# Selective scan and feed-forward of the second layer as one pipeline over pairs of tiles

**Profiler page.** One profiled execution on the slowest core, in us unless ns is written; L12 is line 12 of the kernel. 1 busy time (PEld: TensorE's weight loads), 2 busy tenths in 40 slices (PEclk: granted clock), 3 DMA queues, 4 the chain that ended last, 5 costly groups with the idle time before them and its releaser, 6 DMA issues.

```text
span 760.3 us, 11778 instructions
## 1 busy us (share of the span) xinstructions
PE 663.7 (87%) x3616; PEld 502.9 (66%) x3616; DVE 386.0 (51%) x1059; ACT 255.0 (34%) x617; POOL 67.5 (9%) x84
## 2 busy tenths in 40 slices
PE   4687787899899998799999999999787888878998
PEld 2354454465788986477577577577466776767886
DVE  2467656443311213367267168169286969792221
ACT  1263452713111110243333333243171727352210
POOL 1001011004001003100000002000002111110000
PEclk9999989989999999899999999999986968788999
DMA  9906298901298851514304303300000000000000
GB/s 263 318 17 176 74 338 315 267 7 56 85 348 295 301 192 56 190 69 123 87 0 113 95 0 104 104 1 2 0 1 0 0 0 0 0 0 1 14 14 28
DMA packets 54009, 77.08 MB, mean 101 GB/s; under 512 B 5173, under 2 KB 42646, under 8 KB 53982
## 3 DMA queue, kind: packets, MB, share of 16 engines
q1 hardware_dynamic: 52446, 72.54, 30.9%
q0 software_dynamic: 1536, 4.20, 1.6%
HBM read 68.57 MB, written 8.16 MB: 101 GB/s over the span
## 4 chain that ended last, share of the span: by engine, by line
PE 73%; DVE 8%; issue 7%; ACT 6%; DMA 3%; POOL 1%; SPq 0%; DVEq 0%; POOLq 0%; ACTq 0%
PE ps L1429 65%; DMA big<-expert_in 2%; PE ps L1726 2%; PE ps L1442 2%; PE ps L1743 2%; PE ps L1831 1%; POOL big L621 1%; DVE big L1383 1%; DVE big L433 1%; DVE big L1361 1%; ACT big L859 1%; ACT L732 1%; DMA big<-in_consts 1%; ACT big L717 1%; DVE big L1239 1%
## 5 line engine op out<-in xcount | busy, mean ns | idle before, releaser
L1429 PE MATMUL ps<-big 128*128 128x256 f32 (+13 forms) x3120 | 610.6, 367 | 43.0 <-DVE big L1378 7.8
L1429 PEld LDWEIGHTS ps<-big 128*128 128x128 f32 (+5 forms) x3120 | 443.6, 186 | 175.5 <-issue 77.6
L442 POOL TENSOR_TENSOR big<-big 128x2 f32<-128x2 f32 x28 | 19.9, 710 | 404.3 <-DVE big L426 400.4
L808 ACT ACTIVATE big<-ps,big 128x257 f32<-128x257 f32 x64 | 30.5, 476 | 74.3 <-DVE big L1244 43.7
L1145 DVE TENSOR_TENSOR big<-big,ps 128x512 f32<-128x512 f32 x16 | 11.0, 689 | 68.5 <-ACT big L774 68.5
L1442 PE MATMUL ps<-big 128*128 128x128 f32 x80 | 16.1, 346 | 29.3 <-DVE big L433 21.4
L1239 DVE TENSOR_REDUCE big<-ps 128x1 f32<-128x257 f32 x64 | 27.1, 423 | 20.6 <-PE ps L1429 20.6
L1442 PEld LDWEIGHTS ps<-big 128*128 128x128 f32 x80 | 11.3, 171 | 35.5 <-DVE big L433 17.2
L672 ACT COPY big<-ps 128x512 f32<-128x512 f32 x20 | 11.7, 586 | 67.4 <-PE ps L1442 67.4
L1218 DVE TENSOR_SCALAR big<-ps 64x256 f32<-64x256 f32 x32 | 13.4, 417 | 39.8 <-ACT big L801 39.8
L1312 DVE SCALAR_TENSOR_TENSOR big<-big 128x256 f32<-128x256 f32 x72 | 29.5, 478 | 1.5 <-ACT big L839 1.5
(11 more groups left out here) (171 smaller groups left out, 524.1 us busy)
## 6 DMA issues: line engine op xcount, KB each, us to landing
big<-in_e_gu SPq DMA_DIRECT2D x16, 1024.0 KB, 8.5
big<-in_ctx_N SPq DMA_DIRECT2D x16, 768.0 KB
big<-in_ctx_T SPq DMA_DIRECT2D x16, 514.0 KB
big<-in_e_dn SPq DMA_DIRECT2D x16, 512.0 KB, 9.6
big<-in_ctx_T SPq DMA_DIRECT2D x16, 257.0 KB
big<-in_ctx_last SPq DMA_DIRECT2D x8, 384.0 KB
expert_in<-big SPq DMA_DIRECT2D x1, 2944.0 KB, 19.2
big<-expert_in SPq DMA_DIRECT2D x16, 128.0 KB, 6.4
```

Of the source, the lines that this page charges most:

```text
L808: nc.scalar.activation(pr3[s % 4], bank[s % 2][:, 0:KEYS], ACT.Exp, bias=nmx3[:, s % 4:s % 4 + 1], accum_out=sm3[:, s % 4:s % 4 + 1]).then ...
L1429: return nc.tensor.matmul(o, l, r, start=first, stop=last)
```

**Starting point.**

- median of 3 runs: 764.86 us (762.51, 764.86, 769.45)
- profiled execution, first to last instruction: 760.3 us
- scan, four pairs: 547.5 to 691 us
- feed-forward, four pairs: 691.5 to 757.6 us
- last store: up to the end, 760.3 us

**Task.**

```python
def _mamba2(u, ...):                     # u = layernorm(layernorm(x)) * ln_w + ln_b
    z, xBC, dt = split(u @ in_proj_w.T)  # 512, 768, 8 columns
    xBC = silu(causal_conv4(xBC) + conv_b)
    x, Bm, Cm = split(xBC)               # 512 (8 heads of 64), 128, 128
    dt = softplus(dt + dt_bias); A = -exp(A_log)
    def step(h, inputs):
        h = h * exp(dtk * A) + dtk * xk * Bk
        return h, sum(h * Ck)
    y = (ys + Dp * x) * silu(z)
    y = y * rsqrt(mean(y * y) + eps) * norm_w
    return y @ out_proj_w.T
```

**Modification.** Scan and feed-forward become one sequence of five turns, written out without loops. Turn i does the scan of pair p = i and, between its steps, the output projection and the feed-forward of pair q = i - 1. The order of each engine in a turn is in PIPELINE: a step with `<` belongs to the pair before, one with `>` to the next. `Turns` gives each of these steps its semaphore value.

In the scan itself:

- The two norms need one set of statistics: the second's variance follows from the first's, and one power of four columns gives both. The inner norm's part in the residual is made by ScalarE in place (xr0, xr1). The norm's weight and bias are applied by ScalarE as it copies the transposes out (uT0, uT1).
- The decay no longer comes from cumulative rows. VectorE makes R = dt*A times a triangle of 32 columns, one matmul with a constant ("later") gives all differences of 2 tiles and 8 heads (D, 512 columns), and one Exp gives the decay; M multiplies it, repeated over 4 sequences, with the masked scores.
- Steps p15 to p3 of the dt series become one square over 112 elements and one scan instruction over 128 elements (dt_horner).
- Silu is ScalarE's own function, in place of tanh and a product.
- z and y are made with channels on partitions; y's matmuls have 64 output rows each, in halves of a bank. The transposes of y and their copies go. D*x is VectorE's (ya0 to ya3). The sum of squares is one Square over both tiles and 8 matmuls with a column of ones (ssq).
- ln_w, ln_b and D are loaded as columns and not broadcast. Buffers move; `cv` is double.
- TensorE waits for the last attention pair's add before its first scan step.

```diff
+PIPELINE = {
+    "late_tensor": """
+        tr dt xbc2 xbc0 xbc1 <ssq <out D z0 z1 G <ftr <g0 <u0 <g1 <u1 xs0 xs1 <g2 <u2 y0 y1 <down""",
+    "late_scalar": """
+        uT0 uT1 <square dt_exp xp2 tap3_4 tap3_5 xp0 tap3_0 tap3_1 xp1 tap3_2 tap3_3 silu2 silu0 decay xr0 xr1 z_silu0 z_silu1
+        <xnT silu1 <fsilu0 <fsilu1 <fsilu2""",
+    "late_vector": """
+        dt_raw dt_abs dt_pos tap0_4 tap0_5 tap1_4 tap1_5 tap2_4 tap2_5 dt_2e dt_r dt_s dt_s2 dt_horner dt_p dt dtA R
+        tap0_0 tap0_1 tap1_0 tap1_1 tap2_0 tap2_1 <mean_square <xs0 <xs1 <fstats0 <fstats1 <fmean0 <fmean1 <fvar tap0_2 tap0_3
+        <fnorm0 <fnorm1 tap1_2 tap1_3 tap2_2 tap2_3 gm0 gm1 M0 M1 <h0 >stats0 >stats1 >mean0 >mean1 >var1 >var2 <h1
+        >xr_scale >xr_bias >u0 >u1 xdt0 xdt1 <h2 ya0 ya1 ya2 ya3 yz0 yz1 <fx""",
+    "late_gpsimd": """
+        <rms <frstd >rstd""",
...
+            def late_scalar(i):
+                p, q = i, i - 1
+                scan, ffn = p < NPAIR, q >= 0
+                if scan:
+                    cv = cv2[p % 2]
+                    act.wait_ge(*PL.after("tr", p))
+                    for k in range(2):
+                        nc.scalar.activation(uT4[:, k, :], bank[0][:, k * PW:(k + 1) * PW], ACT.Identity, bias=m_lnb[:, k:k + 1],
+                                             scale=m_lnw[:, k:k + 1]).then_inc(AL.done(f"uT{k}", p), 1)
+                if ffn:
+                    act.wait_ge(*VL.after("yz1", q))
+                    nc.scalar.activation(ysq, y4, ACT.Square).then_inc(AL.done("square", q), 1)
+                if scan:
+                    act.wait_ge(*VL.after("dt_abs", p))
+                    nc.scalar.activation(dts["e"], dts["a"], ACT.Exp, scale=-1.0).then_inc(AL.done("dt_exp", p), 1)
+                    for n in (2, 0, 1):
+                        pb = bank[(2, 4, 1)[n]]
+                        act.wait_ge(*PL.after(f"xbc{n}", p))
+                        nc.scalar.copy(xp[:, 2 * n:2 * n + 2, :, TAPS - 1:TAPS - 1 + S],
+                                       view(pb, "p (c b s) -> p c b s", c=2, s=S)).then_inc(AL.done(f"xp{n}", p), 1)
+                        for c in (2 * n, 2 * n + 1):
+                            nc.scalar.activation(cv[:, c, :], pb[:, c % 2 * PW:(c % 2 + 1) * PW], ACT.Identity, bias=m_cb[:, c:c + 1],
+                                                 scale=m_conv[:, c, TAPS - 1:TAPS]).then_inc(AL.done(f"tap3_{c}", p), 1)
+
+                    def silu(n):
+                        act.wait_ge(*VL.after(f"tap2_{2 * n + 1}", p))
+                        nc.scalar.activation(cv[:, 2 * n:2 * n + 2, :], cv[:, 2 * n:2 * n + 2, :], ACT.Silu).then_inc(AL.done(f"silu{n}", p), 1)
+
+                    silu(2)
+                    silu(0)
...
+                    act.wait_ge(*PL.after("D", p))
+                    nc.scalar.activation(view(dec, "p j h t -> p (j h t)"), bank[3], ACT.Exp).then_inc(AL.done("decay", p), 1)
+                    act.wait_ge(*VL.after("u1", p))
+                    for j in range(2):
+                        nc.scalar.activation(x[:, 2 * p + j, :], x[:, 2 * p + j, :], ACT.Identity, bias=xr_b[:, j:j + 1],
+                                             scale=xr_a[:, j:j + 1]).then_inc(AL.done(f"xr{j}", p), 1)
+                    for n in range(2):
+                        act.wait_ge(*PL.after(f"z{n}", p))
+                        nc.scalar.activation(view(zs[:, 2 * n:2 * n + 2, :], "p c t -> p (c t)"), bank[4 + n], ACT.Silu)\
+                            .then_inc(AL.done(f"z_silu{n}", p), 1)
+                if ffn:
+                    act.wait_ge(*PL.after("ftr", q))
+                    nc.scalar.copy(view(xnT5, "p a b -> p (a b)"), bank[0]).then_inc(AL.done("xnT", q), 1)
+                if scan:
+                    silu(1)
+                if ffn:
+                    for n in range(3):
+                        act.wait_ge(*PL.after(f"g{n}", q))
+                        nc.scalar.activation(view(sg5[:, 2 * n:2 * n + 2, :], "p c t -> p (c t)"), bank[(1, 3, 1)[n]], ACT.Silu,
+                                             scale=1.0 / 127.0).then_inc(AL.done(f"fsilu{n}", q), 1)
...
+            def scan_stats(p):
+                st, mv, ve, _ = LN4
+                for j in range(2):
+                    nc.vector.bn_stats(st[:, j, :], x[:, 2 * p + j, :]).then_inc(VL.done(f"stats{j}", p), 1)
+                for j in range(2):
+                    dve.wait_ge(*VL.after(f"stats{j}", p))
+                    nc.vector.bn_aggr(mv[:, j, :], st[:, j, :]).then_inc(VL.done(f"mean{j}", p), 1)
+                dve.wait_ge(*VL.after("mean1", p))
+                nc.vector.tensor_scalar_add(ve[:, 0:2], mv[:, :, 1], EPS4).then_inc(VL.done("var1", p), 1)
+                nc.vector.tensor_scalar(ve[:, 2:4], mv[:, :, 1], 1.0 + EPS4, EPS4 * EPS4, ALU.mult, ALU.add).then_inc(VL.done("var2", p), 1)
+
+            def scan_norm(p):
+                _, mv, _, rstd = LN4
+                dve.wait_ge(*GL.after("rstd", p))
+                if p > 0:
+                    dve.wait_ge(*AL.after("xr1", p - 1))
+                    dve.wait_ge(*PL.after("tr", p - 1))
+                nc.vector.tensor_scalar_add(xr_a, rstd[:, 0:2], 1.0).then_inc(VL.done("xr_scale", p), 1)
+                nc.vector.scalar_tensor_tensor(xr_b, mv[:, :, 0], -1.0, rstd[:, 0:2], ALU.mult, ALU.mult).then_inc(VL.done("xr_bias", p), 1)
+                for j in range(2):
+                    nc.vector.tensor_scalar(u4[:, j, :], x[:, 2 * p + j, :], mv[:, j, 0:1], rstd[:, 2 + j:3 + j], ALU.subtract,
+                                            ALU.mult).then_inc(VL.done(f"u{j}", p), 1)
...
+                    s_all = view(dts["s"], "p j h -> p (j h)")
+                    s_seven = s_all.unsqueeze(2).broadcast_to((P, 2 * HM, 7))
+                    nc.vector.tensor_tensor(hn_s[:, :, 1:8], s_seven, s_seven, ALU.mult).then_inc(VL.done("dt_s2", p), 1)
+                    dve.wait_ge(*VL.after("dt_s2", p))
+                    nc.vector.tensor_tensor_scan(view(hn, "p n c -> p (n c)"), view(hn_s, "p n c -> p (n c)"), K["horner"], 0.0,
+                                                 ALU.mult, ALU.add).then_inc(VL.done("dt_horner", p), 1)
...
+                    heads = (P, 2 * HM, S)
+                    nc.vector.tensor_tensor(view(R4, "p j h t -> p (j h) t"), view(dts["dtA"], "p j h -> p (j h)").unsqueeze(2).broadcast_to(heads),
+                                            K["tri32"].unsqueeze(1).broadcast_to(heads), ALU.mult).then_inc(VL.done("R", p), 1)
...
+                    dve.wait_ge(*PL.after("ssq", q))
+                    nc.vector.tensor_scalar(ssq, bank[7][:, 32:34], 1.0 / DIN, 1e-5, ALU.mult, ALU.add).then_inc(VL.done("mean_square", q), 1)
+                    dve.wait_ge(*GL.after("rms", q))
+                    dve.wait_ge(*AL.after("xr1", q))
+                    dve.wait_ge(*PL.after("out", q))
...
+                    dve.wait_ge(*AL.after("decay", p))
+                    for j in range(2):
+                        four = (P, HM, BT, S)
+                        dve.wait_ge(*VL.after(f"gm{j}", p))
+                        nc.vector.tensor_tensor(view(M4[j], "p h (b t) -> p h b t", t=S), dec[:, j].unsqueeze(2).broadcast_to(four),
+                                                view(gm4[j], "p (b t) -> p b t", t=S).unsqueeze(1).broadcast_to(four), ALU.mult)\
+                            .then_inc(VL.done(f"M{j}", p), 1)
...
+            def late_tensor(i):
+                p, q = i, i - 1
+                scan, ffn = p < NPAIR, q >= 0
+                cv = cv2[p % 2]
+
+                def gate_up(n):
+                    for w, bk, tag in ((f_g, (1, 3, 1)[n], "g"), (f_u, (2, 6, 2)[n], "u")):
                         for c in (2 * n, 2 * n + 1):
                             for k in range(2):
+                                last = mm(bank[bk][:, c % 2 * PW:(c % 2 + 1) * PW], w[:, k, c * P:(c + 1) * P], xnT5[:, k, :], k == 0, k == 1)
+                        last.then_inc(PL.done(f"{tag}{n}", q), 1)
+
+                if scan:
+                    pe.wait_ge(*VL.after("u1", p))
+                    for j in range(2):
+                        for k in range(2):
+                            last = nc.tensor.transpose(bank[0][:, k * PW + j * P:k * PW + (j + 1) * P], u4[:, j, k * P:(k + 1) * P], ident)
+                    last.then_inc(PL.done("tr", p), 1)
+                    pe.wait_ge(*AL.after("uT1", p))
+                    if i >= 2:
+                        pe.wait_ge(*VL.after("fx", i - 2))
+                    for j in range(2):
+                        for k in range(2):
+                            last = mm(bank[7][:, j * HM:(j + 1) * HM], uT4[:, k, j * P:(j + 1) * P], m_in[:, k, DTC:DTC + HM], k == 0, k == 1)
+                    last.then_inc(PL.done("dt", p), 1)
+                    for n in (2, 0, 1):
+                        for c in range(2):
+                            for k in range(2):
```

(84 more changed lines are left out.)

528 lines of the change are left out of this document (164 added, 364 removed).

**Outcome.** Change in run time: -3.9%.

The changed kernel takes 734.01 us (median of 4 runs, 733.14 to 735.77) against 763.68 us before (761.72 to 769.45): a ratio of 0.961, with an interval of 0.957 to 0.965. The profiled run took 733.14 us, its span is 731.4 us, and the mean clock 0.942. The forecast was 741 us.

What follows compares the result with a forecast made beforehand. TensorE was taken to bound the full turns. Turns of 32, 42.9, 2 x 39.9 and 31.5 sum to 186.2 us against 210.1; the 23.9 us difference applied to the 764.86 median gives 741 us, range 725 to 757.

Steps and rivals of the forecast that it cites:

- Turn 1, "3.0 us more, 42.9": Turn 1: the low clock from turn 0's y lasts some 8 us into it, adding 3.0 us, to 42.9.
- I take no loss: Full turns: TensorE's two waits, 1.3 and 1.5 us, lie among nearly unbroken matmuls and cost no clock.
- y at 2.6 us, lower end 2.4: TensorE, full turn: y's 16 matmuls of 128 columns take 2.6 us, between ends of 2.4 and 4.0.
- uT 1.3, xnT 1.5 us: Full turns: TensorE idles 1.3 us for uT and 1.5 us for xnT, ScalarE's copies of transposes.
- Of which the two loads are the cause: Full turns: two ScalarE table loads cause TensorE's 1.5 us wait for xnT ahead of gate and up.
- Nothing taken, up to 2 us of gain: Last attention pair: the norm's second half leaves VectorE's queue; no gain counted, up to 2 us possible.
- VectorE's chain up to fnorm: Full turn: fnorm ends at 18.9 us, TensorE arrives at 18.4; a few us longer would make the forecast wrong.
- Turn 0 at 32 and turn 4 at 31.5: Pipeline ends: turn 0, scan alone, takes 32 us; turn 4, output projection and feed-forward alone, 31.5 us.
- stays warm: Rival: no low clock follows turn 0 and the last turn keeps it; with xnT in time 727 us; chance 0.16.
- Low clock takes the full turns: Rival: short waits drop the clock for 20 us a full turn, 771 us; chance 0.08 together with no overlap.
- does not overlap: Rival: an in-order wait makes full turns 53.5 us, 41 us more; chance 0.08 together with low clock throughout.
- 16 of 23.9 us to removed work and 8 to filled waits: Both stages: of 23.9 us gained, 16 are TensorE work taken out (163 to 147 us), 8 filled waits.

Runs made afterwards that it cites:

- filled run: Matmuls with unused results put ahead of the scan, in turn 0's three gaps and ahead of turn 4's norm, against the changed kernel; 728.43 us, ratio 0.953.
- the repeat: The changed kernel run once more with nothing changed, as the base for the kernels beside it; 734.19 us, ratio 0.961.

**Why the prediction was right, and where it was not.**

The median fell 7 us below the forecast: inside the range of 725 to 757, but below the band of 736 to 746 that was given half of the chance. The mechanism held: TensorE bounds the full turns (16 unused matmuls of 3.57 us lengthen a turn by 2.7 to 3.1), the order lets it run, and the ends of the pipeline keep their losses. The size was off in these steps.

- *Turn 1, "3.0 us more, 42.9"*: mis-sized and for another reason. It took 40.1. I let the low clock of y last into the turn; the full clock was back at the turn's first transposes, and the 1.7 us that are lost come after the wait for uT. This is 2.8 of the 3.4 us between the forecast stage (186.2) and the measured one (182.8).
- *"I take no loss" for the two waits of a full turn*: wrong in turn 3 (and, as said, in turn 1), 1.7 us each. The filled run shows turn 1 without it, the run with extra matmuls moves it to turn 2, and the one in another order has none in a full turn, turn 1 with its wait of 1.11 us included. What decides whether a given 1.11 us wait drops the clock is open.
- *y at 2.6 us, lower end 2.4*: measured 2.0, and 3.68 for 5.2 at the low clock. That is 0.6 us in each of three turns and 1.5 in turn 0. The nearest row was the right shape (4.72 us at twice the columns), and y came even below its half.
- *uT 1.3, xnT 1.5 us*: measured 1.11, and 1.44 in turn 2 and between 0.96 and 1.44 in turns 1 and 3. "Of which the two loads are the cause" was half right: without loads 0.68 stay.
- *"Nothing taken, up to 2 us of gain" in the attention*: 2.4 us were gained. *VectorE's chain up to fnorm*, the sign that I would be wrong, was on time: TensorE did not wait for it in a full turn.
- *Smaller sizes*: the scan instruction took 0.425 us (0.35), the power of four columns 1.01 us on GpSimd (about 0.95 with its wait). Neither is late for TensorE in a full turn.
- *Turn 0 at 32 and turn 4 at 31.5* came out at 31.7 and 31.5, with a part of luck. In turn 0 the waits stood elsewhere: 2.1 us before xs for my 4.2, and 4.1 before y for my 2.2, because the next pair's statistics and norm, which I had in the walk, ended later. In turn 4 another execution of the same kernel shows 29.3.

The 7.0 us between forecast and median are these: the stage 3.4 us shorter, its start 1.6 earlier (within what it moves by itself), and 2.0 us from setting the span against the median, which lies 2.6 us above it now (734.01 and 731.4) where I had carried over the 4.6 of before.

Of the rivals, "stays warm" (727) was not the case as made, but the filled run (728.43) comes near it on purpose: its turn 0 is at 0.94, and turn 3 and the start of turn 4 still lose. "Low clock takes the full turns" and "does not overlap" fell with the stretches at 0.96 and 1.00 and the feed-forward matmuls between those of the scan. The split of the gain was half wrong: I gave 16 of 23.9 us to removed work and 8 to filled waits; the run without overlap puts 11 to 15 us on the operations (15.4 with the attention's gain) and 15 to 16 on the overlap (up to 19 by the repeat's stage), which in its full turns ends the wait for xdt (4.9 us in pair 1) and also the low clock that followed it in each pair.
